# First attention ordered by halves of the queries: sixteen turns of the row maxima instead of eight

## The chip, the cores and the metric

The kernel runs on the 8 NeuronCores of one Trainium2 chip, each core with the same program on its own data. A core has five engines with a queue each: TensorE (PE; PEld are its weight loads), VectorE (DVE), ScalarE (ACT), GpSimd (POOL) and SyncE (SP), which here issues the DMAs. They order themselves by semaphores alone. The metric is the time on the device in microseconds, of the slowest core. Three runs of the kernel before gave 623.84, 622.47 and 623.00 us, median 623.0.

## What is computed

A layer of attention, feed-forward, attention, feed-forward, each added to x. Only the first attention is touched here. Cut to it, the reference is:

```python
x = x + _L0_attn_a_ref(_layernorm(x), w_qkv, w_proj, b_proj)

def _L0_attn_a_ref(x, w_qkv, w_proj, b_proj):      # x: 4 x 1024 x 128
    qkv = (x @ w_qkv).reshape(B, L, 3, 16, 8)      # 16 heads of 8 elements
    ...
    attn = jnp.einsum('bhid,bhjd->bhij', q, k) * scale
    attn = attn + phi_bias(L)[None, None]          # log(exp(-|pos_i - pos_j|) + 1e-8)
    attn = jax.nn.softmax(attn, axis=-1)
    out = jnp.einsum('bhij,bhjd->bhid', attn, v)
    ...
    return out @ w_proj + b_proj
```

## The kernel before, in words

`attend_a` (L747) does the first attention of 1024 queries against 1024 keys for 16 heads, two heads at a time: eight pairs. The tokens are sorted by position, so that the bias needs no matrix: the values are weighed on one of two sides, and only the 128 x 128 blocks on the diagonal are multiplied by a table (`near`, L870, POOL).

For each pair the work goes through these stages, spread over the engines:

- **Maxima.** For each block of 128 queries and each half of the keys a maximum tile: PE makes the scores of both heads (`max_score`, L1034, two matmuls of 512 columns into one of two buffers `psM`), DVE reduces them (`maximum`, L930). A pair has 16 such tiles. Then DVE takes the larger of the two halves (`most_of`, L938), POOL splits it into three bf16 parts (`split_max`, L832 to L838; DVE does it for the first pair), PE turns the parts (`turn_max`, L1063, also into a `psM` buffer), DVE copies them to SBUF (`take_turned`, L947), and SP writes them with two DMAs into three further rows of the queries (L856). With these rows the scores come out with their maximum subtracted.
- **Scores.** Keys by queries, 128 x 512 for one head (`score`, L1027), into three buffers `psS`. The first score of a pair waits for the DMAs.
- **Exponentials.** ACT, one for each score (L912), into a ring `prob` of four blocks of keys.
- **Values.** PE multiplies the exponentials by the weighed values (`values`, L1091), 256 queries of both halves at a time, into four groups of 32 partitions of `psO`. Where the diagonal cuts the 256 columns they are done in two pieces.
- **Output.** ACT empties `psO` (`take_out`, L901), POOL weighs it (L875), PE turns it (`turn_out`, L1071, into a `psM` buffer), DVE divides by the sums (`normalize`, L953 and L957).

The order on each engine is written out by hand. `events(i)` lists for each pair what uses a `psM` buffer, by block of keys `kb`; PE, DVE and the waits all count by it. The loop of PE (`pair`, L1097) goes through eight blocks of keys; for each it does four scores (first half of the queries for both heads, then the second half), after each score one matmul of a maximum tile of a later pair, and after every second score the values of two blocks earlier. Four tiles of pair i + 1 stand ahead of pair i; its other twelve end at kb = 5, the turn stands at kb = 6, and the first score of pair i + 1 comes after kb = 7. The output of the pair before is turned at kb = 3.

Ahead of the loop stand all 16 maximum tiles of the first pair, then eight spare matmuls (`keep_busy`, L1054), the turn, three tiles of the second pair and eight more spare matmuls. SP issues the loads of the later heads (`load_parts`, L69) before it waits for the first turn, and after the DMAs of each turn's maxima the loads of later stages (`prefetch`, from L2015), of which the first has x, two weights and `perm`, 2 MB.

The lines that matter:

```python
    AHEAD = 4          # L757
    EARLY = 3
    LAST = NT - 1 - AHEAD // 2
    TURN = LAST + 1
    OUT = 3
...
                pe.wait_ge(m_split, 5 * p + 5)
                pe.wait_ge(use_done, r - 1)
                mm.transpose(psM[which][:, 0:P // 2].bitcast(BF16),
                             mparts[:], t["identb"][:]).then_inc(use_ready, 1)
```

Of the kernel before, what the change touches and what calls it, by code (L numbers as in the profile page):

```python
# [746 lines left out]
def attend_a(nc, t, d):  # L747
# [17 lines left out]
    def events(i):  # L765

        out = []
        for kb in range(NT):
            ahead = 1 if kb <= LAST else 2
            if i + ahead < NPAIR:  # L770
                out += [(kb, "max", j) for j in range(2)]
            if kb == TURN and i + 1 < NPAIR:
                out.append((kb, "turn", 0))
            if i == 0 and EARLY + kb < AHEAD:
                out.append((kb, "late", EARLY + kb))
            if kb == OUT and i > 0:
                out.append((kb, "out", 0))
        return out


    first = 2 * NT + 1 + EARLY
    start = {0: first}
    for n in range(NPAIR):
        start[n + 1] = start[n] + len(events(n))

    def use(i, kb, kind, tile=0):

        r = start[i] + events(i).index((kb, kind, tile))
        return r, r % 2

    def use_of_turn(p):
        return (2 * NT, 0) if p == 0 else use(p - 1, TURN, "turn")

    with ExitStack() as c:
        def sb(n, s, dt): return c.enter_context(nc.sbuf_tensor(n, s, dt))
        def ps(n, s, dt): return c.enter_context(nc.psum_tensor(n, s, dt))

        q, k, near = t["aa_q"], t["aa_k"], t["aa_near"]
        prob = sb("aa_prob", [P, 4, 2, L], F32)
        vst = t["aa_vst"]  # L800
        mx = sb("aa_mx", [P, 2, 2, NT], F32)
        most = sb("aa_most", [P, 2 * NT], F32)
        mrest = sb("aa_mrest", [P, 2 * NT], F32)
        mparts = sb("aa_mparts", [P, P], BF16)
        mT = sb("aa_mT", [3 * 2 * NT, P], BF16)
# [8 lines left out]
         m_zeroed, oT_copied, oT_ready, inverted, o_split, o_last) = (t["sems_a"][n] for n in A_SEMS[:15])  # L814

# [10 lines left out]
        def split_max(queue, engine, p):  # L826

            by_head = mparts[:, 0:6 * NT].rearrange("p (h s t) -> p h s t", h=2, s=3)
            parts = [by_head[:, :, part, :] for part in range(3)]
            whole, rest = (x[:].rearrange("p (h t) -> p h t", h=2) for x in (most, mrest))  # L830
            queue.wait_ge(m_split, 5 * p + 1)
            engine.tensor_copy(parts[0], whole).then_inc(m_split, 1)  # L832
            queue.wait_ge(m_split, 5 * p + 2)
            engine.tensor_tensor(rest, whole, parts[0], ALU.subtract).then_inc(m_split, 1)
            queue.wait_ge(m_split, 5 * p + 3)
            engine.tensor_copy(parts[1], rest).then_inc(m_split, 1)
            queue.wait_ge(m_split, 5 * p + 4)
            engine.tensor_tensor(parts[2], rest, parts[1], ALU.subtract).then_inc(m_split, 1)  # L838

        block = c.enter_context(nc.Block())  # L840

        @block.sync
        def _(sp):

            sp.dma_start(t["null_diag"][:], d["b_diag"]).then_inc(t["null_landed"], 16)
            sp.dma_start(t["null_b"][DB:B_M], d["b_nrows"]).then_inc(t["null_landed"], 16)
            sp.dma_start(t["null_raw"][:, :, 0:DB], d["null_v"]).then_inc(t["null_landed"], 16)
            for part in range(3):
                load_parts(sp, t, d, 1, part)
            for p in range(NPAIR):  # L850

                sp.wait_ge(use_done, use_of_turn(p)[0] + 1)
                for h in range(2):
                    row = h * A_ODD + A_M
                    to = q[row:row + 3, p * 2 + h, :].rearrange("r (i e) -> r i e", e=P)
                    sp.dma_start(to, mT[h * 3 * NT:(h + 1) * 3 * NT, :]).then_inc(m_loaded, 16)  # L856

                sp.wait_ge(m_loaded, 32 * p + 32)
                prefetch(sp, t, d, p)

        @block.gpsimd
        def _(pool):
            null_values(nc, pool, t)

            def pair(i):
                for kb in range(NT):

                    pool.wait_ge(exp_done, (i * NT + kb) * 4 + 2 + 2 * (kb // (NT // 2)))
                    p = prob[:, kb % 4, :, kb * P:(kb + 1) * P]
                    nc.gpsimd.tensor_tensor(p, p, near[:, kb, :].unsqueeze(1).broadcast_to([P, 2, P]), ALU.mult)\  # L870
                      .then_inc(near_done, 1)
                    if kb == 1 and i > 0:

                        pool.wait_ge(oT_copied, i)
                        nc.gpsimd.tensor_tensor(oT[:], oT[:], t["aa_back"][:], ALU.mult).then_inc(oT_ready, 1)  # L875
                    if kb == 3:
                        spread_null_values(nc, t, i)
                    if kb == LAST and i + 1 < NPAIR:
                        pool.wait_ge(use_ready, use_of_turn(i)[0] + 1)
                        split_max(pool, nc.gpsimd, i + 1)  # L880
                    if kb == SPLIT and 0 < i < NPAIR - 1:
                        pool.wait_ge(use_done, use(i, OUT, "out")[0] + 1)
                        for n, (op, args) in enumerate(split_steps(i - 1)):
                            op(nc.gpsimd, *args).then_inc(o_split, 1)
                            pool.wait_ge(o_split, (i - 1) * 2 + n + 1)

            pool.wait_ge(consts, 16 * A_CONSTS)
            for i in range(NPAIR):
                pair(i)

        @block.scalar
        def _(act):
            nc.scalar.activation(warm[:], t["identf"][:, 0:1], ACT.Exp)

            def take_out(i):

                act.wait_ge(pv_done, i * NT + NT)
                if i > 0:

                    act.wait_ge(use_ready, use(i, OUT, "out")[0] + 1)  # L900
                nc.scalar.activation(oT[:], psO[:], ACT.Copy).then_inc(oT_copied, 1)  # L901

            def pair(i):
                for kb in range(NT):
                    at = i * NT + kb
                    for half in range(2):
                        for h in range(2):
                            act.wait_ge(s_ready, at * 4 + 2 * half + h + 1)
                            if h == half == 0 and at >= 4:

                                act.wait_ge(pv_done, at - 3)
                            nc.scalar.activation(prob[:, kb % 4, h, half * 512:half * 512 + 512],  # L912
                                                 psS[(at * 4 + 2 * half + h) % 3][:],
                                                 ACT.Exp).then_inc(exp_done, 1)
                    if kb == 1 and i > 0:
                        take_out(i - 1)

            for i in range(NPAIR):
                pair(i)

        @block.vector
        def _(dve):
            v = nc.vector

            def maximum(p, tile, r, which):
                dve.wait_ge(use_ready, r + 1)
                if tile == 0 and p > 0:

                    dve.wait_ge(m_split, 5 * p - 4)
                v.tensor_reduce(mx[:, tile % 2, :, tile // 2], psM[which][:].rearrange("p (h q) -> p h q", h=2), AX.X,  # L930
                                ALU.max, negate=True).then_inc(use_done, 1)

            def most_of(p, r):

                dve.wait_ge(use_done, r + 1)
                if p > 0:
                    dve.wait_ge(m_split, 5 * p)
                v.tensor_tensor(most[:].rearrange("p (h t) -> p h t", h=2), mx[:, 0], mx[:, 1], ALU.min)\  # L938
                 .then_inc(m_split, 1)

            def take_turned(p):

                r, which = use_of_turn(p)
                dve.wait_ge(use_ready, r + 1)
                if p > 0:
                    dve.wait_ge(m_loaded, 32 * p)
                v.tensor_copy(mT[:], psM[which][0:3 * 2 * NT, 0:P // 2].bitcast(BF16)).then_inc(use_done, 1)  # L947

            def normalize(i, r, which):

                o = psM[which][:, 0:NT // 2 * 4 * VG].rearrange("p (c g e) -> p c g e", c=NT // 2, e=VG)
                dve.wait_ge(use_ready, r + 1)
                v.reciprocal(rsum[:], o[:, :, :, DA]).then_inc(inverted, 1)  # L953
                dve.wait_ge(inverted, 2 * i + 1)
                for h in range(2):
                    to = t["o_a"][:, :, i * 2 + h, :].rearrange("p (f c) e -> p f c e", f=2)
# [4 lines left out]
                dve.wait_ge(use_done, r + 1)  # L961
# [8 lines left out]
            def pair(i):  # L970
                for kb, kind, tile in events(i):
                    r, which = use(i, kb, kind, tile)
                    if kind == "max" and kb <= LAST:
                        maximum(i + 1, AHEAD + 2 * kb + tile, r, which)
                        if kb == LAST and tile == 1:
                            most_of(i + 1, r)
                    elif kind == "max":
# [1248 lines left out]
```

## Time and profile before

| | |
|---|---|
| median of three runs | 623.0 us |
| profiled execution, its own time | 623.83 us |
| its span on the slowest core, core 5 | 621.9 us |
| spans of the other cores | 618.4 to 620.4 us |
| first attention on core 5: first maximum matmul | 30.0 us |
| first score, last weighing of the output | 55.0, 233.7 us |
| busy in the span: PE, DVE, ACT, POOL | 85%, 75%, 67%, 47% |
| mean granted TensorE clock of the cores | 0.901 to 0.914 |

The time is that of the slowest core with what lies around its span. A busy share is a mean over four stages, of which only the first attention, some 200 us, is touched. A row of the timeline gives the start and the length in microseconds, the engine, the line, the operation and what it writes and reads, and in brackets how long the engine had been idle and for whom it waited. A matmul's length in it is longer than the distance to the next one, since matmuls overlap. The granted clock is 1.00 at 2.4 GHz and 0.50 at 1.2 GHz.

### The profile page before, as it was taken

The page shows a single profiled execution, that of the slowest core. Times are in us where ns is not written, and L with a number is a line of the kernel's source. Part 1 is how long each engine was busy: PE and PEld are TensorE (multiplying, and loading weights), DVE is VectorE, ACT ScalarE, POOL GpSimd, SP SyncE. Part 2 cuts the span into 40 slices and gives each one's busy share as a digit, 9 for nine tenths or more (in the row PEclk, how much of TensorE's full clock was granted, in tenths as well). Part 3 has the DMA queues.
Part 4 walks back from the last instruction along what each step waited for, and adds up shares of the span by engine and source line. Part 5 has one row for each costly group of instructions (what it writes and reads, how often), then busy time and mean ns, then how long its engine had stood idle before and what let it go on. Part 6 is the DMA issues. An engine that isn't in the chain of part 4 may idle for free. (4 is left out here: it accounts for less than half of the span.)

```text
span 621.9 us, 15742 instructions; the slowest of 8 cores (618.4 to 621.9 us)
## 1 busy us (share of the span) xinstructions
PE 528.5 (85%) x6254; PEld 323.4 (52%) x6254; DVE 466.1 (75%) x845; ACT 418.9 (67%) x823; POOL 293.5 (47%) x381
## 2 busy tenths in 40 slices
PE   3258998998998897686967999998979999999865
PEld 2102232332233233453435798897448788889844
DVE  4597889897898302674997799985997689896374
ACT  2502788796787881544774689899777388989551
POOL 4120554553555551350872466664772266656172
PEclk9655799997899997896996799999989699999997
DMA  4494201000000005602355100000255100000710
GB/s 117 153 136 115 107 7 38 2 2 3 2 1 8 3 1 189 218 2 40 62 107 103 19 4 4 3 4 18 50 107 111 19 4 3 3 6 4 227 45 18
DMA packets 28282, 32.02 MB, mean 51 GB/s; under 512 B 6317, under 2 KB 23863, under 8 KB 27455
## 3 DMA queue, kind: packets, MB, share of 16 engines
q1 hardware_dynamic: 28209, 31.01, 20.3%
q8 instruction: 51, 0.84, 0.5%
q14 instruction: 22, 0.18, 0.1%
HBM read 21.63 MB, written 1.84 MB: 38 GB/s over the span
## 5 line engine op out<-in xcount | busy, mean ns | idle before, releaser
L912 ACT ACTIVATE aa_prob<-aa_psS 128x512 f32<-128x512 f32 x256 | 139.6, 596 | 59.4 <-PE aa_psS L1027 57.6
L930 DVE TENSOR_REDUCE aa_mx<-aa_psM 128x2 f32<-128x1024 f32 x128 | 148.8, 1218 | 19.5 <-PE aa_psM L1034 18.6
L1781 ACT ACTIVATE tb_hi<-b_psS 128x512 f16<-128x512 f32 x144 | 87.9, 610 | 31.1 <-PE b_psS L1677 25.8
L1833 POOL TENSOR_TENSOR tb_lo<-tb_full,tb_hi 128x512 f16<-128x512 f32 x64 | 73.9, 1157 | 71.2 <-ACT tb_full L1781 70.6
L1338 DVE TENSOR_REDUCE tb_nm<-b_psM 128x1 f32<-128x512 f32 (+7 forms) x128 | 92.1, 752 | 12.0 <-PE b_psM L1315 10.5
L1034 PE MATMUL aa_psM<-aa_k,aa_q 48*128 48x512 bf16 x256 | 79.0, 439 | 23.7 <-DVE aa_mx L930 12.2
L870 POOL TENSOR_TENSOR aa_prob<-aa_prob,aa_near 128x256 f32<-128x256 f32 x64 | 46.7, 730 | 96.3 <-ACT aa_prob L912 96.2
L1676 PE MATMUL b_psS<-tb_qa,tb_ka 128*128 128x128 f16 x576 | 90.1, 223 | 2.3 <-DMA tb_qb<-tb_turned 0.6
L1677 PE MATMUL b_psS<-tb_qb,tb_kb 94*128 94x128 f16 x576 | 89.7, 223 | 0.0
L1781 ACT ACTIVATE tb_full<-b_psS 128x512 f32<-128x512 f32 x144 | 87.9, 611 | 0.0
L1027 PE MATMUL aa_psS<-aa_q,aa_k 51*128 51x512 bf16 x256 | 83.2, 404 | 3.5 <-DMA aa_q<-aa_mT 3.4
L1854 DVE TENSOR_TENSOR tb_lo<-tb_full,tb_hi 128x512 f16<-128x512 f32 x80 | 56.1, 701 | 17.6 <-ACT tb_full L1781 17.0
L1711 PE MATMUL b_psO<-tb_v,tb_hi 128*128 128x65 f16 x576 | 66.5, 194 | 0.9 <-POOL tb_lo L1833 0.9
L1713 PE MATMUL b_psO<-tb_v,tb_lo 128*128 128x65 f16 x576 | 66.7, 194 | 0.0
L1712 PE MATMUL b_psO<-tb_v,tb_hi 128*128 128x64 f16 x576 | 66.4, 192 | 0.0
L1676 PEld LDWEIGHTS b_psS<-tb_qa,tb_ka 128*128 128x128 f16 x576 | 56.0, 100 | 5.6 <-ACT tb_full L1781 3.4
L1677 PEld LDWEIGHTS b_psS<-tb_qb,tb_kb 94*128 94x128 f16 x576 | 57.4, 100 | 0.0
L1313 PE MATMUL b_psM<-tb_kc,tb_qb 91*128 91x512 f16 x192 | 53.9, 355 | 3.6 <-DVE tb_nm L1338 1.5
L1711 PEld LDWEIGHTS b_psO<-tb_v,tb_hi 128*128 128x128 f16 x576 | 54.2, 98 | 4.5 <-ACT tb_full L1781 1.0
L1712 PEld LDWEIGHTS b_psO<-tb_v,tb_hi 128*128 128x128 f16 x576 | 53.0, 98 | 0.8 <-issue 0.3
L1713 PEld LDWEIGHTS b_psO<-tb_v,tb_lo 128*128 128x128 f16 x576 | 53.0, 97 | 0.0
L1091 PE MATMUL aa_psO<-aa_prob,aa_vst 128*32 128x256 f32 (+1 forms) x576 | 43.8, 389 | 1.3 <-ACT aa_oT L901 1.3
(259 smaller groups left out, 1065.4 us busy)
## 6 DMA issues: line engine op xcount, KB each, us to landing
tw<-in_tw_dram SPq DMA_DIRECT2D x2, 2048.0 KB, 13.4
perm<-in_perm_dram SPq DMA_DIRECT2D x1, 2048.0 KB, 11.6
tb_kb<-tb_ka SPq DMA_DIRECT2D x8, 256.0 KB, 4.6
tb_ka<-tb_ka SPq DMA_DIRECT2D x8, 256.0 KB, 3.9
tb_qa<-in_tw_dram SPq DMA_DIRECT2D x1, 2048.0 KB, 9.9
tb_ka<-in_tw_dram SPq DMA_DIRECT2D x1, 2048.0 KB, 16.9
parts<-pa_parts SPq DMA_DIRECT2D x6, 256.0 KB, 2.5
tb_qb<-tb_qa SPq DMA_DIRECT2D x6, 256.0 KB, 3.4
```

Source lines behind the costliest of these rows:

```text
L912: nc.scalar.activation(prob[:, kb % 4, h, half * 512:half * 512 + 512], psS[(at * 4 + 2 * half + h) % 3][:], ACT.Exp).then_inc(exp_done, 1)
L930: v.tensor_reduce(mx[:, tile % 2, :, tile // 2], psM[which][:].rearrange("p (h q) -> p h q", h=2), AX.X, ALU.max, negate=True).then_inc(us ...
L1027: mm.matmul(psS[at % 3][:], head(k, rows[h], i * 2 + h, kb * P, (kb + 1) * P), head(q, rows[h], i * 2 + h, half * 512, half * 512 + 512), ...
L1034: return mm.matmul(psM[which][:, h * 512:h * 512 + 512], head(q, qk_rows[h], p * 2 + h, qb * P, (qb + 1) * P), head(k, qk_rows[h], p * 2 + ...
L1338: ins = v.tensor_reduce(nm[:, q:q + 1], M[:, col:col + (q + 1) * P], AX.X, ALU.max, negate=True)
L1676: m.matmul(out, row("ka", P, n, *keys), row("qa", P, n, *queries), start=True, stop=False)
L1677: ins = m.matmul(out, row("kb", B_ROWS, n, *keys), row("qb", B_ROWS, n, *queries), start=False, stop=(q != kb))
L1711: m.matmul(out, hi[:, r, cols], v1, start=False, stop=False, skip_group_check=True)
L1712: m.matmul(out[:, 0:DB], hi[:, r, cols], v2, start=False, stop=False, skip_group_check=True)
L1713: ins = m.matmul(out, lo[:, r, cols], v1, start=False, stop=(q == kb), skip_group_check=True)
L1781: a.activation(to[:, r, :], psS[(par + u) % 2][:], ACT.Exp).then_inc(s["exp_done"], 1)
L1833: p.tensor_tensor(lo[:, r, :], full[:, r, :], hi[:, r, :], ALU.subtract).then_inc(s["lo_pool"], 1)
```

## The change

The unit of order becomes a half of the queries of a pair. A pair has 16 steps (`STEPS`): eight blocks of keys for the first 512 queries, then eight for the second. A step g has the two scores of its 512 queries (both heads), the maximum tile g + 13 (`LEAD`), and the values of step g - 4 (`LAG`), for the 512 queries of the step. Of the 16 maximum tiles of a pair the first eight belong to the first half and the second eight to the second half; after each eight there is a `most_of`, a split (now always on POOL), a turn, a copy and two DMAs. So there are 16 turns of 24 rows instead of eight of 48. The turn of a half stands four steps ahead of its first score, which is in step 12 for a first half and in step 4 for a second.

In step 4 of a pair no values are done, and step 5 does two sets. The output is turned in step 7. Ahead of the loop stand maximum tiles 0 to 10, the eight spare matmuls, the first turn, tiles 11 and 12 and eight more spare matmuls. The ring `prob` holds eight steps of one half instead of four blocks of two. To keep four groups of `psO` in use, the 512 columns of a step are read as blocks of 128 by parity (`f`); pieces follow where the diagonal cuts, and `back` in the constants and the order of `o_a` in `normalize` follow that layout. SP waits for each turn; `prefetch` stays with the first half of a pair.

```diff
-    AHEAD = 4
-    EARLY = 3
-    LAST = NT - 1 - AHEAD // 2
-    TURN = LAST + 1
-    OUT = 3
-    SPLIT = 6
+    KB = NT
+    STEPS = 2 * KB
+    TOTAL = NPAIR * STEPS
+    LEAD = 13
+    FIRST_TURN = 10
+    TURN = 4
+    OUT = 7
+    LAG = 4
+    RING = 8
+    SPLIT = 9
+    NULLS_AT = 7
     SPARE = 8
...
+    def events(g):
+
+        i, at = divmod(g, STEPS)
+        out = [("max", g + LEAD)] if g + LEAD < TOTAL else []
+        if (g + TURN) % KB == 0 and 0 < (g + TURN) // KB < 2 * NPAIR:
+            out.append(("turn", (g + TURN) // KB))
+        if at == OUT and i > 0:
+            out.append(("out", i - 1))
         return out
...
+    ahead = [("max", u) for u in range(FIRST_TURN + 1)] + [("turn", 0)] + [("max", u) for u in range(FIRST_TURN + 1, LEAD)]
+    uses = ahead + [e for g in range(TOTAL) for e in events(g)] + [("out", NPAIR - 1)]
+    number = {e: r for r, e in enumerate(uses)}
...
-        prob = sb("aa_prob", [P, 4, 2, L], F32)
+        prob = sb("aa_prob", [P, RING, 2, 512], F32)
...
-            for p in range(NPAIR):
-
-                sp.wait_ge(use_done, use_of_turn(p)[0] + 1)
+            for G in range(2 * NPAIR):
+                p, half = divmod(G, 2)
+
+                sp.wait_ge(use_done, number["turn", G] + 1)
                 for h in range(2):
                     row = h * A_ODD + A_M
...
+                    to = q[row:row + 3, p * 2 + h, half * 512:half * 512 + 512].rearrange("r (i e) -> r i e", e=P)
+                    sp.dma_start(to, mT[h * 12:(h + 1) * 12, :]).then_inc(m_loaded, 16)
+
+                sp.wait_ge(m_loaded, 32 * G + 32)
+                if half == 0:
+                    prefetch(sp, t, d, p)
...
+            def step(g):
+                i, at = divmod(g, STEPS)
+                half, kb = divmod(at, KB)
+                if has_near(g):
+                    pool.wait_ge(exp_done, 2 * g + 2)
...
+                if at == LAG and i > 0:
+
+                    pool.wait_ge(oT_copied, i)
+                    g_.tensor_tensor(oT[:], oT[:], t["aa_back"][:], ALU.mult).then_inc(oT_ready, 1)
+                if at == NULLS_AT:
+                    spread_null_values(nc, t, i)
...
+                last = g + LEAD
+                if (last + 1) % KB == 0 and last < TOTAL:
+                    split_max(last // KB)
+
+            split_max(0)
             null_values(nc, pool, t)
...
+            for g in range(TOTAL):
+                i, at = divmod(g, STEPS)
+                for h in range(2):
+                    act.wait_ge(s_ready, 2 * g + h + 1)
+                    if h == 0 and g >= RING:
+
+                        act.wait_ge(pv_done, g - RING + 1)
+                    nc.scalar.activation(prob[:, g % RING, h, :], psS[(2 * g + h) % 3][:], ACT.Exp).then_inc(exp_done, 1)
+                if at == LAG - 1 and i > 0:
+                    take_out(i - 1)
...
+                v.tensor_reduce(mx[:, part, :, tile], buffer_of(("max", u))[:].rearrange("p (h q) -> p h q", h=2), AX.X,
                                 ALU.max, negate=True).then_inc(use_done, 1)
...
+                if (u + 1) % KB == 0:
+                    most_of(u // KB)
...
+            def turn_max(G):
+
+                pe.wait_ge(m_split, 5 * G + 5)
+                pe.wait_ge(use_done, number["turn", G] - 1)
+                mm.transpose(buffer_of(("turn", G))[:, 0:P // 2].bitcast(BF16), mparts[:], t["identb"][:])\
+                  .then_inc(use_ready, 1)
...
+            def values(g):
...
+                pe.wait_ge(exp_done, 2 * g + 2)
+                pe.wait_ge(near_done, nears(g))
+                if at == 0 and i > 0:
+                    pe.wait_ge(oT_copied, i)
+
+                p = prob[:, g % RING].rearrange("p h (b f e) -> p h f b e", f=2, e=P)
...
+                whole = [f for f in range(2) if side(f, 0) == side(f, 1)]
+                pieces = [(f, 0, 2, side(f, 0)) for f in whole]
+                pieces += [(f, b, b + 1, side(f, b)) for b in range(2) for f in range(2) if f not in whole]
...
+            for g in range(TOTAL):
+                u = g + LEAD
+                for h in range(2):
+                    score(g, h)
+                    if u < TOTAL:
+                        if h == 0:
+                            free_for(u)
+                        ins = max_score(u, 1 - h)
+                        if h:
+                            ins.then_inc(use_ready, 1)
...
+                if g >= LAG and (g < STEPS or g % STEPS != LAG):
+                    if g >= STEPS and g % STEPS == LAG + 1:
+                        values(g - LAG - 1)
+                    values(g - LAG)
+                for e in events(g):
+                    other(e)
```

## Rows read from the trace of the kernel before

**Rows 1.** Spans and mean granted clock of the cores.
```profile
core 0: 620.4 us, clock 0.906
...
core 5: 621.9 us, clock 0.904
```

**Rows 2.** Timeline of DVE, core 5: start, length, line L947, the copy of each pair.
```profile
99.25 0.20 DVE L947 COPY aa_mT<-aa_psM 48x128 bf16<-48x128 bf16 x1
...
142.04 0.21 DVE L947 COPY aa_mT<-aa_psM 48x128 bf16<-48x128 bf16 x1
...
166.03 0.21 DVE L947 COPY aa_mT<-aa_psM 48x128 bf16<-48x128 bf16 x1
...
188.44 0.21 DVE L947 COPY aa_mT<-aa_psM 48x128 bf16<-48x128 bf16 x1
...
208.98 0.22 DVE L947 COPY aa_mT<-aa_psM 48x128 bf16<-48x128 bf16 x1 [1.51 <-PE aa_psM L1063]
```

**Rows 3.** Timeline of PE, core 5: one step in a dense stretch.
```profile
92.31 0.39 PE L1027 MATMUL aa_psS<-aa_q,aa_k 51*128 51x512 bf16 x1
...
92.85 0.64 PE L1091 MATMUL aa_psO<-aa_prob,aa_vst 128*32 128x256 f32 x8
93.42 0.39 PE L1027 MATMUL aa_psS<-aa_q,aa_k 51*128 51x512 bf16 x1
```

**Rows 4.** Timeline of core 5: the turn of the second pair's maxima and its boundary.
```profile
75.16 0.32 DVE L938 TENSOR_TENSOR aa_most<-aa_mx 128x16 f32<-128x16 f32 x1
75.35 0.39 PE L1027 MATMUL aa_psS<-aa_q,aa_k 51*128 51x512 bf16 x1
...
75.58 2.36 DVE L930 TENSOR_REDUCE aa_mx<-aa_psM 128x2 f32<-128x1024 f32 x2
...
76.95 0.22 PE L1063 MATMUL aa_psM<-identb,aa_mparts 128*128 128x128 bf16 x1 [0.43 <-DVE aa_mx L930]
77.10 0.39 PE L1027 MATMUL aa_psS<-aa_q,aa_k 51*128 51x512 bf16 x1
...
77.86 0.20 DVE L947 COPY aa_mT<-aa_psM 48x128 bf16<-48x128 bf16 x1
78.00 0.39 PE L1034 MATMUL aa_psM<-aa_k,aa_q 48*128 48x512 bf16 x2 [0.51 <-DVE aa_mx L930]
...
79.10 0.39 PE L1027 MATMUL aa_psS<-aa_q,aa_k 51*128 51x512 bf16 x1
...
80.82 0.39 PE L1027 MATMUL aa_psS<-aa_q,aa_k 51*128 51x512 bf16 x1 [0.54 <-DMA aa_q<-aa_mT]
```

**Rows 5.** Timeline of PE, core 5: first values of pair 1; turn of pair 0's output.
```profile
86.29 0.64 PE L1091 MATMUL aa_psO<-aa_prob,aa_vst 128*32 128x256 f32 x8 [0.43 <-ACT aa_oT L901]
...
90.19 1.08 PE L1071 MATMUL aa_psM<-aa_pick,aa_oT 128*128 128x36 f32 x8
...
91.20 0.39 PE L1027 MATMUL aa_psS<-aa_q,aa_k 51*128 51x512 bf16 x1
```

**Rows 6.** Timeline of core 5: first copy, first score, issue of `perm`, ninth step.
```profile
51.00 0.22 DVE L947 COPY aa_mT<-aa_psM 48x128 bf16<-48x128 bf16 x1 [1.02 <-PE aa_psM L1063]
...
54.95 0.60 PE L1027 MATMUL aa_psS<-aa_q,aa_k 51*128 51x512 bf16 x1
...
56.74 0.43 SPq L2019 DMA_DIRECT2D perm<-in_perm_dram  x1
...
69.81 0.39 PE L1027 MATMUL aa_psS<-aa_q,aa_k 51*128 51x512 bf16 x1
```

**Rows 7.** Windows, core 5: last columns are granted clock, DMA share and GB/s.
```profile
50.50:51.00 0.50, 0.50 (x4) 0.21 (x3) 0.00 (x0) 0.00 (x0) 0.00 (x0) 0.50 0.39 78
```

**Rows 8.** DMA issues of the page: KB each, median us from issue to landing.
```profile
perm<-in_perm_dram SPq DMA_DIRECT2D x1, 2048.0 KB, 11.6
```

**Rows 9.** Windows of L1091 alone, core 0: PE and PEld busy, granted clock, DMA.
```profile
138.81:142.22 3.41, 0.93 (x18) 0.33 (x18) 1.00 0.02 5
142.22:145.00 2.78, 1.88 (x20) 0.49 (x12) 0.50 0.02 4
```

More of the change, by code:

```diff
@@ L756, in attend_a, with nears, has_near @@
     NPAIR = HA // 2
-    AHEAD = 4
-    EARLY = 3
-    LAST = NT - 1 - AHEAD // 2
-    TURN = LAST + 1
-    OUT = 3
-    SPLIT = 6
-    SPARE = 8
[L765 to L777, printed above, removed]
-        return out
[L781 to L792, printed above, removed]
+    KB = NT
[9 more added lines that the diff above has]
+    NULLS_AT = 7
+    SPARE = 8
+    def events(g):
[5 more added lines that the diff above has]
+            out.append(("out", i - 1))
+        return out
+    ahead = [("max", u) for u in range(FIRST_TURN + 1)] + [("turn", 0)] + [("max", u) for u in range(FIRST_TURN + 1, LEAD)]
+    uses = ahead + [e for g in range(TOTAL) for e in events(g)] + [("out", NPAIR - 1)]
+    number = {e: r for r, e in enumerate(uses)}
+    def nears(g):
+        i, at = divmod(g, STEPS)
+        half, kb = divmod(at, KB)
+        return i * NT + (min(kb, NT // 2 - 1) + 1 if half == 0 else max(kb, NT // 2 - 1) + 1)
+    def has_near(g):
+        half, kb = divmod(g % STEPS, KB)
+        return kb // (NT // 2) == half
     with ExitStack() as c:
@@ L861, in _ @@
         @block.gpsimd
         def _(pool):
-            null_values(nc, pool, t)
[L865 to L885, printed above, removed]
@@ L887, in _ @@
+            split_max(0)
+            null_values(nc, pool, t)
             pool.wait_ge(consts, 16 * A_CONSTS)
-            for i in range(NPAIR):
-                pair(i)
+            for g in range(TOTAL):
+                step(g)
         @block.scalar
@@ L895, in take_out @@
             def take_out(i):
-                act.wait_ge(pv_done, i * NT + NT)
+                act.wait_ge(pv_done, i * STEPS + STEPS)
                 if i > 0:
-                    act.wait_ge(use_ready, use(i, OUT, "out")[0] + 1)
+                    act.wait_ge(use_ready, number["out", i - 1] + 1)
                 nc.scalar.activation(oT[:], psO[:], ACT.Copy).then_inc(oT_copied, 1)
[L903 to L919, printed above, removed]
+            for g in range(TOTAL):
+                i, at = divmod(g, STEPS)
+                for h in range(2):
[5 more added lines that the diff above has]
+                    take_out(i - 1)
         @block.vector
@@ new lines, in other @@
+            def other(e):
+                kind, which = e
+                if kind == "turn":
+                    turn_max(which)
+                elif kind == "out":
+                    turn_out(which)
+            for e in ahead:
+                if e[0] == "max":
+                    free_for(e[1])
+                    max_score(e[1], 0)
+                    max_score(e[1], 1).then_inc(use_ready, 1)
+                else:
+                    pe.wait_ge(consts, 16 * A_CONSTS)
+                    if SPARE:
+                        keep_busy(psS[0][:], 0, SPARE)
+                    other(e)
@@ L1139, in _ @@
             if SPARE:
                 keep_busy(psS[1][:], 1, SPARE)
-            for i in range(NPAIR):
-                pair(i)
-            for kb in range(NT - 2, NT):
-                for part in range(2):
-                    values(NPAIR - 1, kb, part)
-            turn_out(NPAIR - 1, start[NPAIR], start[NPAIR] % 2)
+            last = number["out", NPAIR - 1]
+            for g in range(TOTAL):
+                u = g + LEAD
+                for h in range(2):
+                    score(g, h)
[5 more added lines that the diff above has]
+                            ins.then_inc(use_ready, 1)
+                    elif SPARE and u not in (TOTAL, TOTAL + 1, TOTAL + 2):
+                        if h == 0 and u == TOTAL + 3:
+                            pe.wait_ge(use_done, last - 1)
+                        keep_busy(psM[last % 2][:, (1 - h) * 512:(2 - h) * 512], 1 - h)
+                if g >= LAG and (g < STEPS or g % STEPS != LAG):
+                    if g >= STEPS and g % STEPS == LAG + 1:
+                        values(g - LAG - 1)
+                    values(g - LAG)
+                for e in events(g):
+                    other(e)
@@ L1151 @@
+            for g in range(TOTAL - LAG, TOTAL):
+                values(g)
+            turn_out(NPAIR - 1)
 A_SEMS = ("consts s_ready exp_done near_done pv_done use_ready use_done m_split m_loaded "
```

263 lines of the change are left out of this document (102 added, 161 removed).

## The prediction

> **What bounds the kernel now.** I read the list of cores first. Core 5 is the last to end, 1.5 us behind core 0 [rows 1]. The profiled execution took 623.83 us against a median of 623.0, so the sum starts from 623.83, and of what core 5 alone loses only 1.5 us counts, as core 0 is next.
>
> Then the rows of L947, the copy of the turned maxima, once for each pair of heads: their spacing is the length of a pair. It is 21.39 us from the copy at 77.86 [rows 4] to that at 99.25; on core 5 two pairs are longer (142.04 to 166.03 is 23.99, the next 22.41), and the last, in which the maxima run out, is 20.54 [rows 2].
>
> What fills a pair? Call two scores (one for each head, 512 queries), the two matmuls of a maximum tile and the values of an earlier step a *step*; a pair has 16. In the dense stretch a step begins at 92.31, its values at 92.85 and the next step at 93.42: 1.11 us, without a gap on PE [rows 3]. So 16 steps are 17.76 us. What is missing to 21.39 stands at four places:
> - The turn. DVE is a tile behind: `most` at 75.16 delays the next maximum to 75.58, and PE turns only when that one is done, at 76.95. The next maximum matmul needs the buffer of the one after it and starts at 78.00. Steps begin at 75.35, 77.10 and 79.10 instead of 1.11 apart: 3.75 - 2.22 = 1.53 us [rows 4].
> - The DMA of the maxima: the next pair begins at 80.82 instead of 79.10 + 1.11, 0.61 us [rows 4].
> - The values of the new pair wait 0.43 us until ACT has emptied psO, and the turn of the output takes PE from 90.19 to 91.20, 1.01 us [rows 5].
>
> Together 17.76 + 1.53 + 0.61 + 0.43 + 1.01 = 21.34, the measured pair. PE is the bound, and what lengthens a pair is where PE meets DVE.
>
> **Start.** 13 maxima stand ahead of the first step instead of 19, and 11 instead of 16 ahead of the first turn. DVE's pitch of a maximum is 1.14 (two from 75.58 to the copy at 77.86, [rows 4]), so five fewer take 5.7 us; `most` now lies between maxima (a maximum begins 0.42 after `most` did, 75.16 to 75.58), and the spare matmuls still stand ahead of the turn. The split moves to POOL and hides behind the three maxima after it. So the first copy comes at 51.00 - 5.7 + 0.5 = 45.8 instead of 51.00 [rows 6]. But its two DMAs are issued on SP behind the loads of the other heads, and those still move data between 50.5 and 51.0 [rows 7]. So the first score cannot come 5.2 us earlier for certain. The ends are 49.8 (it passes the loads) and 52 (it lands a microsecond after them); I take 51.6, nearer to the loads' end as all of them are on one queue, 3.35 us ahead of 54.95 [rows 6].
>
> The Trainium skill ("DMA: Bandwidth & Descriptors", Queues, rings and completion order) states that each DMA engine takes the descriptors of a ring in order. By that rule the start is 51.6; without it 49.8, and the sum below 1.8 us less.
>
> In the first pair a second turn follows, for the second half, in step 4, and its DMAs stand behind the prefetch after the first turn, whose last transfer is `perm`: issued at 56.74, 11.6 us to landing, so until 68.3 [rows 6, 8]. With the start 3.35 us earlier that is 65.0; the DMA behind it gives step 8 at 65.5 to 66.5. If steps 0 to 7 take the 14.86 us that they take now (54.95 to 69.81, at the low clock, [rows 6]), step 8 comes at 66.4 too. I take 66.3: **-3.5 us** at step 8.
>
> **A pair, after.** Removed: the 0.61 us DMA wait (the turn is four steps ahead of its use) and the 0.43 us wait of the values (step 4 skips them, step 5 does two sets). The output's 1.01 stays. Added: a second turn. The one for the first half (in step 12) stands as now, after a step with values, and costs the same 1.53. The one for the second half stands in step 4, where there are no values: PE reaches it early and waits for DVE. Counted from the start of the delayed maximum (75.58 = 0): the step starts at -0.23, the turn at 1.37, the next maximum matmul at 2.42 [rows 4]; the values begin 0.54 later, and two sets take 2 x 0.57 [rows 3], so step 6 begins at 2.42 + 0.54 + 1.14 = 4.10. That is 4.33 for two steps instead of 2.22: 2.11. A pair is 17.76 + 1.53 + 2.11 + 1.01 = 22.41, **1.0 us longer**. Ends: 20 us, where DVE is never late (its 16 maxima at 1.14 plus twice `most` and copy, and the output), and 22.8, where the DMA wait stays at one of the two. POOL's split of the second half lies behind `most` as now, and its near products of steps 0 to 3 have an ample four steps. ACT's 32 exponentials fit in the 17.76. Behind the turn on PE's queue stand the scores of step 5, so ACT waits with it; ACT has the slack. DVE's copy now also waits for the DMAs of the half before it, eight steps back. On SP eight more waits and sixteen more DMAs stand ahead of the later prefetches, which nothing needs before the next stage.
>
> The values' pieces grow from 72 to 80 matmuls a pair, as a half now holds two blocks of each parity. Columns per array group are the same. Bounds: 0, and 0.2 us for each of 14 steps; I take 0.4 in all.
>
> **Sum without the clock.** The copy of pair 1's first half comes 6.9 us after step 8 (four steps, `most`, a maximum): 73.2 against 77.86, -4.7. Five pairs of 22.4 instead of 21.4: +5.0. The sixth against 20.54 [rows 2], as maxima now run to 13 steps before the end instead of 20: +1.9. The rest has one step more and the last turn, less a take-out wait and a DMA wait: +0.8. Pieces +0.4. In all +3.4. Base 623.83 - 1.5 = 622.3, since core 5's two long pairs need not recur: **625.7**.
>
> **The clock.** Core 0's values were busy 0.93 us in the stretch ahead of its fall to 1.2 GHz, and the granted clock is 0.50 in the next [rows 9]. Such a fall lengthened core 5's pairs by 22.41 - 21.39 = 1.0 and by 2.6 us [rows 2]. That stretch is the boundary, where PE has no values from 76.46 (75.35 + 1.11) to 78.54 (78.00 + 0.54) [rows 3, 4]. In the new step 4 it has none from the end of step 3's to 2.42 + 0.54 = 2.96, over 3 us, with only two sets of scores in it. So I expect falls there in some of the seven pairs: three on the slowest core (ends 0 and 15, one for each later turn), at 1.0 each: +3.0. **Forecast 628.5 us** (625.7 + 3.0, rounded).
>
> **Rivals.**
> 1. *The clock holds.* Two of core 5's seven boundaries fell, five did not [rows 2]; the same stretch need not fall. Then 625.7, still slower. Chance 0.2.
> 2. *Faster: DVE is not late at the turns.* The place is the wait of the turn for DVE [rows 4]. If four steps of slack let both turns cost together the 2.1 that turn and DMA wait cost now, a pair stays at 21.4 and no stretch is thin: 622.3 - 4.7 + 0.9 (sixth) + 0.8 = 619.3. It decides below a growth of 0.5 us a pair. For it: the DMA waits and the seven maxima taken from the start are real gains. Against: `most` delays DVE by the same amount ahead of each turn. Chance 0.22.
> 3. *The two cancel.* Pairs grow by about 0.5: 622 to 624. Chance 0.1.
> 4. *Every turn falls.* 15 later turns at 1.0: 640.7, as any turn leaves a stretch thin in values. Chance 0.06. The Trainium skill ("TensorE: Matmul & The Clock Gate", A second HAM failure mode: psum-queue depth-cycling) tells of a kernel whose cycling through PSUM banks left short idles between groups of matmuls, so that the clock went to and fro between its levels; by that rule this rival would hold. The trace bears it out at some boundaries only.
> 5. *The change does not start earlier*, as the first DMA waits for the loads' very end: 1 us more; it only shifts the others.
>
> **How the numbers follow.** The forecast has 0.42. The range 618.5 to 634 reaches from rival 2 to the forecast with eight falls; about 0.1 is left out on each side. The forecast's own range is 626.5 to 632. A measurement of this kernel can tell about 0.2%, 1.25 us, from no change: faster 0.22 (rival 2), same 0.1 (rival 3), slower 0.68 (the rest).
>
> **What would show it.** Right: copies of the maxima alternating over 22.4 us a pair; PE idle about a microsecond ahead of the turn in step 4; step 8 of the first pair waiting for the DMA of the maxima until some 66 us; clock 0.50 in stretches behind step 4; first score near 51.6. Wrong: a pair of 21.4 or less, or no idle time ahead of the transposes, would overturn it; a steady clock with pairs of 22.4 would leave 625.7.

## The result and the profile after

The changed kernel takes 627.82 us, the median of eight runs, against 623.46 us for eight runs of the kernel before: a ratio of 1.0061, 95% interval 1.0042 to 1.008. It is slower, by 4.4 us. Its profiled execution, whose trace is read below, took 630.1 us, the second longest of the eight. Since the granted clock of groups of cores lay low for whole runs on the chips of the experiments (and in one of these eight, of 644.89 us), experiments are read from their traces, and from the spans of those cores whose mean granted clock was above 0.89.

**The cores.** The list of cores of the changed kernel: core 0 ends last, 7.9 us later than it did [rows 1].

```profile
core 0: 628.3 us, clock 0.897
...
core 2: 618.6 us, clock 0.906
...
core 7: 627.4 us, clock 0.904
```

**The length of a pair.** The copy of the turned maxima is now L955, two for each pair. Timeline of DVE on core 0 (start, length):

```profile
76.41 0.20 DVE L955 COPY aa_mT<-aa_psM 24x128 bf16<-24x128 bf16 x1
86.64 0.20 DVE L955 COPY aa_mT<-aa_psM 24x128 bf16<-24x128 bf16 x1
99.73 0.20 DVE L955 COPY aa_mT<-aa_psM 24x128 bf16<-24x128 bf16 x1
...
122.98 0.20 DVE L955 COPY aa_mT<-aa_psM 24x128 bf16<-24x128 bf16 x1
133.20 0.20 DVE L955 COPY aa_mT<-aa_psM 24x128 bf16<-24x128 bf16 x1
144.77 0.20 DVE L955 COPY aa_mT<-aa_psM 24x128 bf16<-24x128 bf16 x1
...
213.22 0.20 DVE L955 COPY aa_mT<-aa_psM 24x128 bf16<-24x128 bf16 x1
```

Take the copies two by two. From 122.98 the halves are 10.22 and 11.57, together 21.79: a pair without a disturbance, 0.40 more than the 21.39 before. From 76.41 they are 10.23 and 13.09, together 23.32. Behind a turn in step 4 a half has one of two lengths on every core, 11.56 to 11.57 or 13.03 to 13.14 (and once, on core 6, 15.92, with the clock low for some 10 us), and the longer one is that of a half in which the clock falls: a fall costs 1.5 us. The six pairs from 76.41 to 213.22 take 136.81, which is 6 x 21.79 and four falls of 1.52. Over all cores 33 of the 56 turns in a step 4 without values have a fall behind them, three to five on each core. Behind the turns in step 12 of these pairs no core has one: those halves take 10.21 to 10.23.

The stretch ahead of a fall, by windows of the values (now L1086) alone on core 0; columns as in [rows 9]:

```profile
84.16:87.57 3.41, 0.50 (x17) 0.18 (x12) 1.00 0.01 2
87.57:90.99 3.42, 2.52 (x36) 1.34 (x28) 0.50 0.03 9
```

The values are busy for 0.50 us, less than ahead of the fall in [rows 9], and the next stretch is granted 0.50, that is 1.2 GHz.

**The turn in step 4.** Timeline of core 1, as [rows 4]:

```profile
172.29 0.65 PE L1086 MATMUL aa_psO<-aa_prob,wb_big 128*32 128x256 f32 x12
172.68 0.30 DVE L947 TENSOR_TENSOR aa_most<-aa_mx 128x8 f32<-128x8 f32 x1
172.86 0.39 PE L1024 MATMUL aa_psS<-aa_q,aa_k 51*128 51x512 bf16 x1
...
172.91 2.34 DVE L936 TENSOR_REDUCE aa_mx<-aa_psM 128x2 f32<-128x1024 f32 x2
...
173.92 0.20 POOL L873 TENSOR_TENSOR aa_mparts<-aa_mrest,aa_mparts 128x8 bf16<-128x8 f32 x1
...
174.26 0.22 PE L1053 MATMUL aa_psM<-identb,aa_mparts 128*128 128x128 bf16 x1 [0.80 <-POOL aa_mparts L873]
...
175.31 0.39 PE L1032 MATMUL aa_psM<-aa_k,aa_q 48*128 48x512 bf16 x2 [0.51 <-DVE aa_mx L936]
...
175.84 1.71 PE L1086 MATMUL aa_psO<-aa_prob,wb_big 128*32 128x256 f32 x20
175.98 1.23 DVE L936 TENSOR_REDUCE aa_mx<-aa_psM 128x2 f32<-128x1024 f32 x1 [0.61 <-PE aa_psM L1032]
```

PE has no values from 172.94 to 175.84, 2.9 us. Without them it reaches the turn early and waits 0.80 us, then 0.51 us more ahead of the next maximum; behind that DVE has nothing for 0.61 us. The row puts the 0.80 us down to POOL, whose last part of the split ends at 174.12; DVE's maximum, which the forecast named, ends at 174.12 as well (the first of the two from 172.91), so this trace does not tell the two apart. What the two steps cost is read where the clock stays at 1.00, on core 0 behind the turn at 132.30:

```profile
130.90 0.39 PE L1024 MATMUL aa_psS<-aa_q,aa_k 51*128 51x512 bf16 x1
...
134.87 0.39 PE L1024 MATMUL aa_psS<-aa_q,aa_k 51*128 51x512 bf16 x1
```

Steps 4 and 5 take 3.97 instead of 2.22: 1.75 us.

**The turn in step 12**, timeline of core 1:

```profile
162.60 0.17 DVE L947 TENSOR_TENSOR aa_most<-aa_mx 128x8 f32<-128x8 f32 x1
162.68 2.35 DVE L936 TENSOR_REDUCE aa_mx<-aa_psM 128x2 f32<-128x1024 f32 x2
162.72 0.39 PE L1024 MATMUL aa_psS<-aa_q,aa_k 51*128 51x512 bf16 x1
...
164.05 0.22 PE L1053 MATMUL aa_psM<-identb,aa_mparts 128*128 128x128 bf16 x1
164.19 0.39 PE L1024 MATMUL aa_psS<-aa_q,aa_k 51*128 51x512 bf16 x1
...
165.09 0.39 PE L1032 MATMUL aa_psM<-aa_k,aa_q 48*128 48x512 bf16 x2 [0.51 <-DVE aa_mx L936]
...
166.19 0.39 PE L1024 MATMUL aa_psS<-aa_q,aa_k 51*128 51x512 bf16 x1
```

Two steps take 166.19 - 162.72 = 3.47 instead of 2.22: 1.25 us, where [rows 4] showed 1.53. The maximum behind `most` starts 0.04 ahead of the step; in [rows 4] it started 0.23 behind it.

**The start.** Timeline of core 0, as [rows 6]:

```profile
46.28 1.64 SPq L846 DMA_DIRECT2D aa_q<-aa_mT  x2
...
52.32 0.58 PE L1024 MATMUL aa_psS<-aa_q,aa_k 51*128 51x512 bf16 x1 [1.94 <-DMA aa_q<-aa_mT]
...
53.76 0.43 SPq L2006 DMA_DIRECT2D perm<-in_perm_dram  x1
...
59.66 1.47 SPq L846 DMA_DIRECT2D aa_q<-aa_mT  x2
...
67.12 0.61 PE L1024 MATMUL aa_psS<-aa_q,aa_k 51*128 51x512 bf16 x1 [2.36 <-DMA aa_q<-aa_mT]
```

The first score comes at 52.32 (50.0 to 53.4 on the eight cores) and waits for the DMA of the maxima. Step 8 begins at 67.12 and waits 2.36 us for the DMA issued behind `perm`. On cores 0 and 7, the two that end last, the clock falls in that wait too, for 6.8 us; on cores 2, 4 and 5 step 8 does not wait at all. So on core 0 the copy at 76.41 is 1.45 us earlier than the one at 77.86 in [rows 4]; on core 7 it comes at 76.97, and on the other six at 69.25 to 74.80, 3.1 to 8.6 us earlier. But the copy in [rows 4] is core 5's. Each core against itself: core 0 has gained 0.72 us and core 7 0.29 us, while core 5, at 72.53, has gained 5.3 us. The copies of core 0 before:

```profile
77.13 0.21 DVE L947 COPY aa_mT<-aa_psM 48x128 bf16<-48x128 bf16 x1
...
205.59 0.22 DVE L947 COPY aa_mT<-aa_psM 48x128 bf16<-48x128 bf16 x1 [1.51 <-PE aa_psM L1063]
```

### The profile page after: what moved, and what is told of

It reads as the page before. It is cut to its first block and busy times, and to the rows that moved or that the text cites. A ratio compares the mean times of both kernels' runs of the same rounds, so it can differ in the third digit from the quotient of the medians.

```text
span 628.3 us, 16213 instructions; the slowest of 8 cores (618.6 to 628.3 us)
## 1 busy us (share of the span) xinstructions
PE 535.5 (85%) x6378; PEld 331.0 (53%) x6378; DVE 468.3 (75%) x857; ACT 419.2 (67%) x823; POOL 300.3 (48%) x417
## 5 line engine op out<-in xcount | busy, mean ns | idle before, releaser
L1024 PE MATMUL aa_psS<-aa_q,aa_k 51*128 51x512 bf16 x256 | 86.0, 414 | 4.3 <-DMA aa_q<-aa_mT 4.3
L1086 PE MATMUL aa_psO<-aa_prob,aa_vst 128*32 128x256 f32 (+1 forms) x640 | 44.7, 378 | 0.0
```

The lines of the kernel that those rows point to most:

```text
L1024: mm.matmul(psS[n % 3][:], head(k, rows[h], i * 2 + h, kb * P, (kb + 1) * P), head(q, rows[h], i * 2 + h, half * 512, half * 512 + 512), s ...
```

## The experiments

The first four kernels ran together, the next four together later (the record has the same chip number for both), and the last one on another chip, each time beside the kernel before. The medians below are over the cores named above.

**1. Values in step 4.** Step 4 does its set of values like any other step, and step 5 no double set.

```diff
-                if g >= LAG and (g < STEPS or g % STEPS != LAG):
-                    if g >= STEPS and g % STEPS == LAG + 1:
-                        values(g - LAG - 1)
+                if g >= LAG:
                     values(g - LAG)
```

> Step 4 of a pair keeps its values, so step 5 does one set. Theory (falls of the clock come from the stretch without values around the turn in step 4, 1.5 us each, four or five a core): no fall behind step 4 any more, every pair 21.4 to 21.6 us as the values now wait some 0.4 us for ACT, first attention 6 to 8 us shorter, 619 to 621.5 us in all. Rival (the order by halves costs the time itself, two turns a pair, and the falls are a by-product): pairs stay at 21.8 and longer, falls go on in half of the pairs, 626 to 628 us.

Measured: 616.58 us in the profiled execution, below the 619 to 621.5 that were expected; cores 613.3 us, against 619.0 for the kernel before on that chip. Windows of core 1 over the middle of the first attention, and the copies of a pair:

```profile
75.00:205.00 130.00, 121.83 (x1428) 42.56 (x1428) 120.09 (x140) 109.61 (x203) 74.37 (x123) 1.00 0.04 8
```

```profile
93.03 0.20 DVE L955 COPY aa_mT<-aa_psM 24x128 bf16<-24x128 bf16 x1
103.25 0.20 DVE L955 COPY aa_mT<-aa_psM 24x128 bf16<-24x128 bf16 x1
114.39 0.20 DVE L955 COPY aa_mT<-aa_psM 24x128 bf16<-24x128 bf16 x1
```

The granted clock is 1.00 throughout, and every pair takes 10.22 + 11.14 = 21.36 us. The take-out wait that the skipped step avoided is back, 0.42 us, and even so step 4 costs less: 147.21 - 143.66 = 3.55 for two steps instead of 2.22, 1.33 us with that wait in it, against 1.75.

```profile
143.66 0.39 PE L1024 MATMUL aa_psS<-aa_q,aa_k 51*128 51x512 bf16 x1
...
147.21 0.39 PE L1024 MATMUL aa_psS<-aa_q,aa_k 51*128 51x512 bf16 x1
```

Everything by which the changed kernel is slower hangs on the lines of this diff.

**2. Step 4 filled.** This separates the clock from the schedule. The skip stays, but in step 4 four matmuls (two heads, two parities) multiply exponentials whose values are already done into a free `psS` buffer that nobody reads; they add work and change no result. The trace records each of these matmuls, like those of the values, as two: four are x8.

```diff
+                elif g >= STEPS:
+                    again(g - LAG - 1, g)
```

> The schedule stays as changed, with two sets of values in step 5; only in step 4, where PE waits for the turn, four matmuls of values already done are done again into a free score buffer. Theory (clock): the waits stay, a pair is 21.8 us in every case, no fall behind step 4, 620.5 to 622.5 us. Rival (schedule): the same 627 to 628 us, or up to 4 us more if the added 0.57 us a pair is not hidden in the wait.

Measured: 619.93 us in the profiled execution; cores 617.3 us. Timeline of PE on core 1 around the turn, and the windows of the same core:

```profile
167.42 0.64 PE L1099 MATMUL aa_psS<-aa_prob,wb_big 128*32 128x256 f32 x8
168.28 0.22 PE L1053 MATMUL aa_psM<-identb,aa_mparts 128*128 128x128 bf16 x1 [0.23 <-POOL aa_mparts L873]
...
169.32 0.39 PE L1032 MATMUL aa_psM<-aa_k,aa_q 48*128 48x512 bf16 x2 [0.51 <-DVE aa_mx L936]
```

```profile
75.00:205.00 130.00, 121.73 (x1450) 43.23 (x1444) 118.09 (x139) 107.12 (x198) 72.89 (x120) 1.00 0.04 8
```

The fill sits where PE waited, so the turn comes no later and pairs stay at 10.22 + 11.57 = 21.79, as in the changed kernel. Yet no core falls in this stretch, and the cores end 5.2 us earlier than the 622.5 us of the changed kernel, which is its median over eight runs and also that of the fourth experiment, with all its falls, on this chip. So the falls come from what PE does in that stretch and not from a schedule that is bad in itself. They are more than the whole loss: without them the changed order ends 1.8 us ahead of the kernel before on that chip (619.05). Of the 4.0 us that still separate it from the first experiment, seven pairs that are 0.43 us longer make 3.0.

**3. Both turns thin.** The other direction: step 12 skips its values too, and step 13 does two sets.

```diff
-                if g >= LAG and (g < STEPS or g % STEPS != LAG):
-                    if g >= STEPS and g % STEPS == LAG + 1:
+                if g >= LAG and (g < KB or g % KB != LAG):
+                    if g >= KB and g % KB == LAG + 1:
```

> Step 12 skips its values too and step 13 does two sets, as 4 and 5 do: the suspected cause twice as often. Theory (clock): about twice as many falls, eight or nine a core, a pair without a fall about 0.5 us longer, 635 to 639 us. Rival (schedule alone): pairs 0.5 us longer, 630 to 632 us, and no more falls than four or five.

Measured: 635.43 us in the profiled execution; cores 629.5 us. Copies of core 5:

```profile
76.06 0.20 DVE L955 COPY aa_mT<-aa_psM 24x128 bf16<-24x128 bf16 x1
86.72 0.20 DVE L955 COPY aa_mT<-aa_psM 24x128 bf16<-24x128 bf16 x1
99.81 0.20 DVE L955 COPY aa_mT<-aa_psM 24x128 bf16<-24x128 bf16 x1
111.99 0.20 DVE L955 COPY aa_mT<-aa_psM 24x128 bf16<-24x128 bf16 x1
123.56 0.20 DVE L955 COPY aa_mT<-aa_psM 24x128 bf16<-24x128 bf16 x1
```

The half behind step 12 now has two lengths as well, 10.66 and 12.18; behind step 4 they stay 11.57 and 13.09. A fall costs 1.5 us in either. Between 70 and 222 us there are 48 of them on the eight cores, against 33: more, but not the eight or nine a core that were expected. A thin stretch makes a fall possible, not certain: on core 1 all seven falls lie behind step 12 and none behind step 4. Which of them fall was not found out.

**4. `perm` in halves.** The 2 MB transfer no longer stands between the first and the second turn's maxima.

```diff
+                if G in (1, 3):
+                    part = slice(G // 2 * 4, G // 2 * 4 + 4)
+                    sp.dma_start(t["perm"][:, part], d["perm"][:, part]).then_inc(..., 16)
-PREFETCH = {0: ("x", "wproj", "bproj", "perm"), ...
+PREFETCH = {0: ("x", "wproj", "bproj"), ...
```

> The 2 MB load of perm is taken out of the first prefetch and issued in two halves, after the DMAs of the second and of the fourth turn. Theory (the DMAs of the second turn wait in the queue behind perm): the ninth step no longer waits for a DMA (up to 2.4 us on some cores), no fall of the clock at 67 us, 625 to 627 us, the falls behind step 4 as before. Rival (the wait has another cause, the turn's own chain): the ninth step still waits until 66 to 68 us on some cores, no change in time.

Measured: the wait at step 8 is gone on all eight cores; each has one wait for the maxima's DMA left, that of the first score (0.75 to 3.99 us). The profiled execution took 638.78 us; the cores take 622.5 us, as the changed kernel did, with the falls behind step 4 as before. `perm` was what step 8 waited for; taking it away is worth nothing that shows beside the falls.

**5. Both, and the first once more.** Values in step 4 with `perm` in halves, and on the same chip values in step 4 alone.

> Values are done in step 4 as in every other step, and perm is loaded in two halves, behind the second and the fourth turn, so that it no longer stands ahead of the second half's maxima. Theory (falls of the clock come from the stretch thin in values, the wait at step 8 from perm ahead of it in the queue): no fall behind step 4, pairs of 21.36 us, no wait for the DMA at step 8 on any core, 615 to 617 us, 0 to 1.5 us below values in step 4 alone. Rival (the wait at step 8 is not on the path that ends last): the same time as values in step 4 alone, though the wait is gone.

> The kernel with values in step 4 alone once more, beside the kernel before on this chip. Theory: no fall behind step 4, pairs of 21.36 us, 616 to 619 us, a ratio of 0.988 to 0.994 to the kernel before. Rival (its earlier lead was the chip's): within 0.2% of the kernel before.

Measured: 612.6 us for the cores of the first, 613.7 of the second, 619.8 of the kernel before. The pairs are 21.36 us in both; only the second has waits at step 8 (cores 3 and 6, 1.43 and 0.62 us). The fastest run of values in step 4 alone was 619.05, its ratio to the kernel before 0.9924 with an interval from 0.9799 to 1.0048, too wide to decide by itself; the spans of the cores decide. `perm` in halves gains 1.1 us at the median of the cores. The latest last score gains nothing: 223.68 on core 3, whose first score waits until 53.63, against 223.42 of the second kernel.

**6. A lead of 14.** The forecast read the wait at the turn as DVE being late. One more step between the last maximum of a half and its turn gives it 1.11 us.

```diff
-    LEAD = 13
+    LEAD = 14
```

> As the kernel with values in step 4 and perm in halves, but with the maxima 14 steps ahead instead of 13, so that three maximum tiles instead of two lie between the last maximum of a half and its turn. Theory (DVE's own work and the two psM buffers set the length of a pair, 16 maxima, two of most and copy, the output and a bubble at each short use of a buffer): pairs stay at 21.3 to 21.4 us and the time within 1.5 us. Rival (the turn comes too early for DVE, as the forecast had it): the turns cost little and pairs shrink to 20.3 to 20.6 us, 5 to 7 us off the time.

Measured: cores 613.9 us, against 612.6 with a lead of 13; the pairs are 10.23 + 11.14 = 21.37. Timeline of core 4 at the turn in step 4:

```profile
123.06 0.23 PE L1056 MATMUL aa_psM<-identb,aa_mparts 128*128 128x128 bf16 x1
...
123.92 0.39 PE L1035 MATMUL aa_psM<-aa_k,aa_q 48*128 48x512 bf16 x2 [0.31 <-DVE aa_mx L939]
...
124.59 2.36 DVE L939 TENSOR_REDUCE aa_mx<-aa_psM 128x2 f32<-128x1024 f32 x2 [0.61 <-PE aa_psM L1035]
```

POOL's parts are ready 1.5 us before the turn, and the turn waits for nothing. But the waits behind it are the same: PE's next maximum needs the other `psM` buffer, which DVE is still reading, and then DVE waits 0.61 us for that matmul. So lateness is not the price of a turn. That the price is the place which the turn takes among the two buffers is argued from these rows; a third buffer, which would show it, was not tried.

**7. The loads of the later heads behind the second turn.** They stood ahead of the first turn in the queue; here all three groups, 2.3 MB, are issued after the second, and `perm` after the fifth and sixth.

```diff
-            for part in range(3):
-                load_parts(sp, t, d, 1, part)
...
+                if G == 1:
+                    for part in range(3):
+                        load_parts(sp, t, d, 1, part)
```

> As the kernel with values in step 4 and perm in halves, but the loads of the later heads are issued behind the second turn instead of ahead of the first, and perm behind the fifth and sixth. Theory (the first maxima wait behind these loads): the first score comes at 49.5 to 50.2 us on all cores, where it lay between 50 and 53.9, and the time falls by 1 to 3 us against values in step 4 with perm in halves. Rival (the wait is the DMA's own way): the first score stays between 50 and 53.9 and the time the same.

Measured: cores 620.4 us, 7.8 more than in the fifth experiment. The first half of it went as the theory said: the first score comes at 48.3 to 49.2 us on all cores, without a wait. But the third turn's maxima now stand behind the loads, as PE's timeline of core 1 shows:

```profile
80.50 0.60 PE L1028 MATMUL aa_psS<-aa_q,aa_k 51*128 51x512 bf16 x1 [7.92 <-DMA aa_q<-aa_mT]
```

The queue's order was the cost at the start, and moving the loads moved the cost.

**8. The loads between the turns.** Two of the three groups, half of the bytes, go ahead of the first turn; the last one behind it; the first prefetch behind the second turn and `perm` behind the fourth and sixth.

```diff
-            for part in range(3):
+            for part in range(2):
                 load_parts(sp, t, d, 1, part)
...
+                if G == 0:
+                    load_parts(sp, t, d, 1, 2)
```

> As the kernel with values in step 4 and perm in halves, but of the three groups of loads for the later heads the last and largest is issued behind the first turn's maxima instead of ahead of them, the first prefetch behind the second turn and perm in halves behind the fourth and sixth. Theory (the first maxima wait behind the loads, and half of the loads fits between two turns, where all of them held up the third turn's maxima for 7.9 us): first score at 48.3 to 49.3 us on all cores without a wait for the DMA, waits at step 8 and at the third half of at most 1 us, pairs of 21.36 us without a fall, last score of every core at 217 to 219.5 us, 612 to 614.5 us, faster than both kernels. Rival (the stretch moved at the start is given back, since the clock rises at a fixed place or the loads hold up a later turn): last scores of 220 to 224 us and 615 to 619 us, as with values in step 4 alone.

Measured: the runs have a median of 625.97 us, against 633.56 for the kernel before on that chip; the ratio of the times is 0.9898, interval 0.9863 to 0.9933. The cores take 611.35 us (18 of the 104 count), against 619.15: 7.8 us less. The first score comes at 48.2 to 49.1 us and no core waits for the maxima's DMA later. The last scores lie at 218.6 to 220.1, half a microsecond past the upper end of what I expected on two cores; the 612 to 614.5 us that I expected of the whole were not reached. This version is faster than the kernel before. The changed kernel did not run on that chip; its cores took 622.5 us elsewhere. This is what the order by halves had to give, once step 4 has values and the queue is in order.

## Why the prediction came out as it did

The sign and the size held: 628.5 was forecast, 627.8 measured, inside the likeliest case's own range. But terms were off and cancelled, so that the size came so close is in part luck.

- **The first pair gained less.** The copy of pair 1's first half was to come 4.7 us earlier on the slowest core; it came 1.45 earlier. First copy (45.8 forecast, 46.04) and first score (51.6, 52.32) were close, and step 8 (66.3) came at 67.12 for the reason given, `perm` ahead of it, which the fourth experiment shows. What was missing is that this wait can itself make the clock fall, as on cores 0 and 7, and that the cores differ: the forecast treated one core, and the slowest is the one on which the start went worst. On core 5, whose rows the forecast used, the copy came 5.3 us earlier, close to the 4.7. The wait was 2.36 and 2.17 us on cores 0 and 7, and 2.16 us on core 5 of the third experiment, whose clock fell too; waits of up to 1.44 us at step 8 left a clock of 1.00 as it was.
- **A pair grew by 0.40, not 1.0.** The terms 1.53 and 2.11 of the two turns were too high: the turn in step 12 costs 1.25. With a total of 21.79 and the output's 1.01, 21.79 - 17.76 - 1.25 - 1.01 leaves 1.77 for step 4, and its rows on core 0 show 1.75. The forecast took the delay by `most` from [rows 4]; over 8 columns instead of 16 it took 0.17 and 0.30 us, and the maximum behind it began 0.27 and 0.18 us sooner relative to the step. The other waits that were to go went.
- **The bound was misread in part.** "PE turns only when that one is done" was read as DVE being late: with a lead of 14 DVE is not late, and the pair is the same. Rival 2 sought the gain in that slack, and so named the wrong place. Yet its pair of 21.4, its price and its sign come true with values in step 4: there the two turns and the take-out wait cost 1.25 + 1.33 = 2.58, where the kernel before paid 1.53 + 0.61 + 0.43 = 2.57 for one turn and two waits. What decided was the skipped set of values.
- **The clock was the largest term, and too small.** Three falls at 1.0 us were forecast on the slowest core; it had four behind step 4, at 1.52 us, 6.1 instead of 3.0. The place was right: only behind step 4, and gone when the step is filled. But without falls the forecast still had the change slower, at 625.7 (rival 1); with step 4 filled the cores end 1.8 us ahead of the kernel before (second experiment). The sign hangs on the falls, which the forecast had only as an addition to a loss.
- **Small terms.** The pieces cost nothing: the step below, PE's timeline of core 1, has eight matmuls of values (x16 in the trace) instead of four and still takes 1.11 us. For the rest, from the last of these copies to the last score, 235.16 - 213.22 = 21.94 stands against 230.30 - 208.98 = 21.32 before, +0.6 where +0.8 was forecast.

```profile
155.05 0.39 PE L1024 MATMUL aa_psS<-aa_q,aa_k 51*128 51x512 bf16 x1
...
155.59 0.65 PE L1086 MATMUL aa_psO<-aa_prob,wb_big 128*32 128x128 f32 x16
156.16 0.39 PE L1024 MATMUL aa_psS<-aa_q,aa_k 51*128 51x512 bf16 x1
```

The sum with the measured terms, from the same base: 622.3 - 1.45 + 5 x 0.40 + 1.25 (sixth pair, 21.79 against 20.54) + 6.1 + 0.6 = 630.8, where the profiled execution took 630.1. An error of 3.2 in the first pair and one of 3.1 in the clock point the same way; the pairs (2.0 instead of 5.0, and 1.25 instead of 1.9 for the sixth) and the pieces point the other way. The forecast's base mixes two cores, the copy of core 5 and the end of core 0. On core 0 alone the sum closes: the first copy 0.72 earlier, 136.81 for the six pairs instead of 205.59 - 77.13 = 128.46 (in which one fall of its own cost 0.9), and 0.27 more behind them, together the 7.9 by which its span grew.

Of the other rivals: the clock did not hold (1), the two did not cancel (3), and the start is earlier, but 0.7 later than forecast (5). Every turn falls (4) went too far: 33 of the turns in step 4 and none in step 12. The Trainium skill ("TensorE: Matmul & The Clock Gate", A second HAM failure mode: psum-queue depth-cycling) tells of a kernel in which short idles between groups of matmuls sent the clock to and fro. This case's traces agree only for the stretch that lacks values; the short waits that every turn has, 0.3 to 0.5 us of PE for DVE, left the clock at 1.00 in the first experiment.

## What to carry to other kernels

A step that skips work to avoid a wait of 0.43 us can cost more than the wait: here it left a stretch without values, and each fall of the clock behind it cost 1.5 us. Look at what PE does in the stretch that a change makes, not only at its waits, and if a hole must stay, filling it with work that nobody reads can be cheaper than leaving it empty. When a small DMA is needed soon, look at what stands ahead of it in its queue at each turn, and spread large loads over the gaps between the small ones.

## What the runs showed of the hardware

- Work that nobody needs made the kernel faster. Four matmuls more for each pair kept the granted clock at 1.00, with pairs of the same 21.79 us and the cores 5.2 us earlier.
- A fall mostly cost the same whichever half it fell in: 13.09 - 11.57 = 1.52 and 12.18 - 10.66 = 1.52.
- A short operation between long ones in a pair of buffers cost both engines here: a turn of 0.22 us on PE and 0.20 on DVE left PE 0.3 to 0.5 us and DVE 0.61 us without work, with a lead of 13 and of 14 alike.
